# Attention on VectorE: the row maxima of the next pair placed ahead of the even tile's sums

### What does this kernel compute?

```python
q = (query @ Wq.T + bq).reshape(B, T, H, D).transpose(0, 2, 1, 3)
k = (key @ Wk.T + bk).reshape(B, S, H, D).transpose(0, 2, 1, 3)
v = (value @ Wv.T + bv).reshape(B, S, H, D).transpose(0, 2, 1, 3)
scores = jnp.einsum('bhtd,bhsd->bhts', q, k) * scale
scores = scores + attn_mask[None, None, :, :]
...
scores = scores + spatial_bias + directional_bias
probs = jax.nn.softmax(scores, axis=-1)
out = jnp.einsum('bhts,bhsd->bhtd', probs, v)
out = out.transpose(0, 2, 1, 3).reshape(B, T, E)
return out @ Wo.T + bo
```

### What does the change do?

In VectorE's loop over pairs the two calls of `maximum` move up, from between the even tile's `concat` and `residual` to a place directly behind `evacuate`. All other engines' lists, and every instruction, stay as they are.

```diff
                         evacuate(a, cg + 1)
                     elif a == 1:
                         early(NEXT[a], 0)
+                    if w < 7:
+                        maximum(even + 2)
+                        maximum(odd + 2)
                     if w:
                         residual(a, odd - 2)
                     if w == 7 and a in ROUTED_AFTER:
                         statistics(ROUTED_AFTER[a], 2)
                     concat(a, even)
                     if w == 7 and a in ROUTED_AFTER:
                         choose(ROUTED_AFTER[a], 0)
-                    if w < 7:
-                        maximum(even + 2)
-                        maximum(odd + 2)
                     residual(a, even)
                     concat(a, odd)
                     if w < 3:
```

### What does the profiler show before the change?

How to read it: one execution, slowest core, us unless ns; L and a number is a source line. 1 busy time by engine, 2 the same in 40 slices (tenths; PEclk the granted TensorE clock), 3 DMA queues, 4 the chain that set the end, 5 groups by cost and what they waited for, 6 DMA issues and landing times.

```text
span 647.5 us, 14411 instructions
## 1 busy us (share of the span) xinstructions
PE 516.2 (80%) x4945; PEld 386.6 (60%) x4945; DVE 377.1 (58%) x1105; ACT 282.8 (44%) x586; POOL 353.4 (55%) x373
## 2 busy tenths in 40 slices
PE   4699977745999578969988898598888888599980
PEld 2487867523777446747877566377677555366650
DVE  4568888593444477647776335656877673144433
ACT  2355644113333122337775344567765241155540
POOL 2858663561444342288965224678974277255550
PEclk9779998556999669969997599779998897699995
DMA  7490000173111690000000000447540012223217
GB/s 196 95 263 2 2 3 6 33 152 79 53 53 30 172 177 13 1 1 3 3 2 2 1 2 1 66 66 121 79 66 3 9 60 79 54 70 78 75 46 194
DMA packets 87201, 38.99 MB, mean 60 GB/s; under 512 B 48357, under 2 KB 84388, under 8 KB 87131
## 3 DMA queue, kind: packets, MB, share of 16 engines
q1 hardware_dynamic: 78299, 29.61, 21.6%
q0 software_dynamic: 3584, 6.36, 3.1%
q10 hardware_dynamic: 5248, 2.11, 1.9%
HBM read 28.99 MB, written 10.11 MB: 60 GB/s over the span
## 4 chain that ended last, share of the span: by engine, by line
PE 52%; issue 12%; DVE 10%; POOL 8%; ACT 8%; DMA 7%; SPq 3%; POOLq 0%; ACTq 0%; DVEq 0%
PE psS L926 6%; PE psT L368 5%; PE psC L949 5%; PE psO L734 4%; PE psL L368 4%; PE psS L693 3%; PE psC L734 3%; PE psS L844 3%; ACT pT L1131 3%; PE psT L860 3%; PE psS L710 2%; PE psQ L680 2%; POOL work L1397 2%; POOL dispatched L1498 2%; PE psO L368 2%
## 5 line engine op out<-in xcount | busy, mean ns | idle before, releaser
L1397 POOL TENSOR_TENSOR work<-work,mx 128x1024 f32<-128x1024 f32 x48 | 90.5, 1904 | 41.2 <-DVE mx L1661 41.2
L1498 POOL DMA_INDIRECT results<-work x64 | 62.2, 971 | 81.0 <-DVE work L1970 62.0
L1131 ACT ACTIVATE pT<-psT 128x512 f32<-128x512 f32 x96 | 53.0, 595 | 32.9 <-PE psT L368 32.9
L368 PE MATMUL psT<-first_tab,work 128*128 128x128 f32 x384 | 58.0, 301 | 8.9 <-ACT work L1124 8.8
L926 PE MATMUL psS<-expert_w,xnF 128*128 x128 | 59.2, 545 | 0.0
L368 PEld LDWEIGHTS psT<-first_tab,work 128*128 128x128 f32 x384 | 49.5, 157 | 15.0 <-ACT work L1124 11.3
L1124 ACT ACTIVATE work<-work 128x1024 f32<-128x1024 f32 x48 | 50.9, 1061 | 15.3 <-POOL work L1397 15.2
L1498 POOL DMA_INDIRECT dispatched<-pay,slot x48 | 47.6, 992 | 17.4 <-issue 13.5
L1661 DVE TENSOR_REDUCE mx<-work 128x16 f32<-128x1024 f32 x48 | 56.1, 1209 | 0.2
L949 PE MATMUL psC<-expert_w,hT 128*128 (+1 forms) x352 | 53.9, 287 | 1.7 <-DVE work L1970 1.7
L949 PEld LDWEIGHTS psC<-expert_w,hT 128*128 128x128 f32 (+1 forms) x352 | 44.6, 192 | 6.5 <-issue 2.8
(11 more groups left out here) (322 smaller groups left out, 1224.1 us busy)
## 6 DMA issues: line engine op xcount, KB each, us to landing
pay<-in_fside_Bx16xSxS SPq DMA_DIRECT2D x32, 256.0 KB, 5.3
work<-dispatched SPq DMA_DIRECT2D x64, 65.0 KB, 1.9
pay<-results SPq DMA_DIRECT2D x12, 256.0 KB, 4.5
expert_w<-in_L_ffn_W SPq DMA_DIRECT2D x1, 2048.0 KB, 8.7
expert_w<-in_L_ffn_W SPq DMA_DIRECT2D x8, 256.0 KB, 6.5
dispatched<-pad_row SPq DMA_DIRECT2D x17, 65.0 KB, 2.8
tok_in<-batch_scratch ACTq DMA_DIRECT2D x2, 512.0 KB, 9.5
results<-work POOLq DMA_INDIRECT x64, 2.3
```

The source lines that it names most:

```text
L368: return nc.tensor.transpose(dst, src, ident[0:k, 0:k])
L1131: act(pT[i % 2][:, 4 * half:4 * half + 4, :].rearrange("p j q -> p (j q)"), psT[:, half, :], ACT.Copy).then_inc(a_pc, 1)
L1397: nc.gpsimd.tensor_tensor(sc[m], sc[m], mx[m][:, :].unsqueeze(2).broadcast_to([P, H, S]), ALU.subtract).then_inc(a_sub, 1)
L1498: nc.gpsimd.indirect_dma_start(dst, bass.IndirectOffsetOnAxis(ap=places, axis=0), src, None, bounds_check=limit, oob_is_err=False).then_in ...
```

### How fast was the old version?

| | before |
|---|---|
| median of 3 runs | 647.09 us (646.66 to 647.86) |
| profiled execution | 649.32 us, span 647.5 us |
| granted TensorE clock, mean | 0.858 |
| PE busy | 516.2 us (80%) |
| DVE busy | 377.1 us (58%) |
| POOL busy | 353.4 us (55%) |
| ACT busy | 282.8 us (44%) |
| the 48 maxima (DVE, L1661) | 56.1 us, 1209 ns each |
| the 48 subtractions (POOL, L1397) | 90.5 us; idle before them 41.2 us, for the maxima |

### What happened to the run time?

Slower: a run takes 3.6% more time than it did.

| | before | changed |
|---|---|---|
| median of 4 runs | 646.92 us (646.66 to 647.86) | 671.14 us (666.87 to 673.26) |
| profiled execution: span | 647.5 us | 670.5 us |
| granted TensorE clock, mean | 0.858 | 0.852 |
| PE busy | 516.2 us | 529.2 us |
| DVE busy | 377.1 us | 373.2 us |

The kernel is slower: ratio 1.0363, 95% interval 1.0326 to 1.0401. The number of instructions is the same, 14411. All ratios leave out the slow executions (over 1.5% above the fastest of the same kernel), so they are not exactly the quotients of the medians beside them.

What follows compares the result with a forecast made beforehand. Where the change acts, TensorE was taken to run in order nearly without a gap, so late VectorE results cost time. About 7.5, 6 and 4 us for the second, third and first attention make 17.5: 647.1 becomes 664.6 us, range 656 to 672.

Steps and rivals of the forecast that it cites:

- Second attention, 1.2 to 1.3 us a pair: Second attention: the even tile's sums end at 314.84, so the transpose of cat comes 1.2 to 1.3 us late.
- Second attention, about 7.5 us over seven pairs, the last two less: Second attention: the delay repeats because the following reading of scores moves too, about 7.5 us over seven pairs.
- Third attention, 0.9 us a pair: Third attention: sums end at 440.05 against a transpose at 439.28, costing 0.9 us a pair.
- About 6 us: Third attention, whole: 0.9 us a pair, with more behind the router's statistics, about 6 us.
- First attention, about 4 us: First attention, whole: late sums delay the output projection, less what the last pair gives back, about 4 us.
- 0.95 us in a pair with layer-norm statistics, 0.1 without: First attention: sums end at 70.38, projection starts at 69.44; 0.95 us in three pairs with statistics, 0.1 without.
- Over 2 us behind the router's statistics: First attention, the pair behind the router's statistics: a loss of over 2 us.
- Up to 1.5 us back in the last pair, where the exponential waits for the subtraction: First attention, last pair: the exponential waits for the subtraction there, and up to 1.5 us come back.
- The other side, 643 us: First attention: earlier exponentials close TensorE's 0.6 us waits, sums' delay hidden; seven pairs give about 4 us; faster 0.04.

### Why was the prediction right, and which terms were not?

**The main cause.** The change made the kernel 24 us slower because VectorE runs its list in order, and two maxima (2.34 us) now stand ahead of the even tile's sums, which TensorE needs soon, while VectorE's idle time ahead of those sums had been only 0.9 us in a steady pair. TensorE's waits for an even tile's `cat` grew from 3.4 to 22.0 us. In the second attention a pair takes 10.00 us instead of 8.80. A kernel in which two reductions without use stood there, and the real maxima stayed behind the sums, had the same 10.00 us a pair and took 1.050 times the kernel before (the change 1.036). With only one of the two maxima moved, a pair took 8.88 us and the kernel 1.005.

Below, a distance is the time from VectorE's first reading of one pair's scores to its first reading of the next pair's; an attention has eight readings and seven distances. The granted clock is given as a share of TensorE's full rate.

**Direction and time: right.** 664.6 us was predicted, 656 to 672, and 671.14 was measured. The measured growth of 24.2 us is 6.7 us more than the forecast of 17.5. The mechanism was right: the sums that TensorE waits for come late by the maxima ahead of them less VectorE's idle time, pair after pair. The total is near the forecast partly by luck, as several terms missed to either side.

**Second attention, 1.2 to 1.3 us a pair: right in the steady pairs.** The transpose of `cat` was to come 1.2 to 1.3 us late, the rest of TensorE's list with it. It came 1.15 us later after the reading of the scores (5.57 us instead of 4.42), and the steady pairs grew by 1.20 us (8.80 to 10.00). That it is TensorE's order that carries the delay on was shown by putting this transpose behind the odd tile's transposes: 9.28 us a pair, so 0.7 of the 1.2 us came back.

**Second attention, about 7.5 us over seven pairs, the last two less: right as a sum, wrong in its parts.** From its first reading of scores to its last it grew by 8.1 us. But the first of the seven pairs did not grow (9.97 to 9.84 us), and the last distance grew most, from 8.12 to 11.52 us. TensorE there, first before, then changed:

```profile
339.36 0.33 PE L368 MATMUL psO<-first_tab,cat 128*128 128x128 f32 x1 [0.69 <-DVE cat L1679]
```

```profile
350.58 0.33 PE L368 MATMUL psO<-first_tab,cat 128*128 128x128 f32 x1 [2.41 <-DVE cat L1679]
...
352.58 1.90 PE L734 MATMUL psC<-vals,pT 128*64 128x18 f32 x32 [0.57 <-ACT pT L1131]
```

TensorE has less to do in this pair, so it waits longer for the late sums: 2.41 us instead of 0.69, or 1.72 of the 3.40 us. The other 1.7 us stand behind this, where the changed kernel ran at the lower of the two clock levels: the 32 products took 1.90 us instead of 1.11.

**Third attention, 0.9 us a pair: right** in the steady pairs, which went from 10.21 and 10.22 to 11.04 and 11.30 us. (The sums were to end at 440.05 us, against a transpose at 439.28. That is 0.77 us; with the 0.1 us from the end of the sums to the transpose it is the 0.9.) "About 6 us" became 7.6 us. Half of that is in its last distance, 7.65 to 11.54 us at a mean granted clock of 0.79 instead of 1.00; in a second profile of the changed kernel, where that clock was 1.00, the distance was 9.84 us.

**First attention, about 4 us: right as a sum, wrong in two terms.** From its third reading of scores to its last it grew by 4.0 us, and with the maxima moved in the first attention alone the kernel took 653.16 us, 4.8 more than before (the interval allows 1.7 to 8.4).

*0.95 us in a pair with layer-norm statistics, 0.1 without.* Two pairs with statistics grew by 1.06 and 0.69 us, and the pair without by 0.68 (8.80 to 9.48 us). So the second size was wrong. The 0.95 had been read from rows of this very pair without statistics (the residual at 66.65 us, the projection's weights at 69.44), and for the 0.1 no reason was given.

*Over 2 us behind the router's statistics.* It was 1.77 us, from 7.71 to 9.48. VectorE's timeline there, first before, then changed:

```profile
88.11 0.28 DVE L1687 TENSOR_TENSOR x<-x,psC 128x128 f32<-128x128 f32 x1
...
88.67 0.79 DVE L1677 TENSOR_TENSOR cat<-psO,rsum 64x128 f32<-64x128 f32 x2
89.48 2.35 DVE L1661 TENSOR_REDUCE mx<-work 128x16 f32<-128x1024 f32 x2
91.86 0.29 DVE L1687 TENSOR_TENSOR x<-x,psO 128x128 f32<-128x128 f32 x1
92.07 0.25 DVE L1669 RECIPROCAL rsum<-psC 128x16 f32<-128x16 f32 x1
```

```profile
87.46 2.35 DVE L1661 TENSOR_REDUCE mx<-work 128x16 f32<-128x1024 f32 x2
89.73 0.28 DVE L1687 TENSOR_TENSOR x<-x,psC 128x128 f32<-128x128 f32 x1
...
90.20 0.78 DVE L1677 TENSOR_TENSOR cat<-psO,rsum 64x128 f32<-64x128 f32 x2
92.01 0.29 DVE L1687 TENSOR_TENSOR x<-x,psO 128x128 f32<-128x128 f32 x1 [1.03 <-PE psO L752]
93.06 0.26 DVE L1669 RECIPROCAL rsum<-psC 128x16 f32<-128x16 f32 x1 [0.77 <-PE psC L734]
```

Before, VectorE took the maxima exactly while TensorE made the projection and the odd tile's products, and never idled. Now both wait in turn: VectorE has nothing to do for 1.03 + 0.77 = 1.80 us. TensorE's mean granted clock was also lower here (0.82 instead of 1.00), but that is not the cause: the pair without statistics, at a clock of 1.00, has the same two waits (1.03 and 0.76 us) and the same 9.48 us.

*Up to 1.5 us back in the last pair, where the exponential waits for the subtraction.* This step failed. TensorE's two waits for the exponential, 1.30 us at its start and 2.34 behind it, were indeed gone, but TensorE waited 2.49 us for `cat`, where it had not waited before, and ran at a lower clock (0.76 instead of 0.87 over 13 to 14 us). From the reading of the scores to the transposes behind this pair it took 9.76 us instead of 9.16. So nothing came back.

**Missing from the sum: the stretches between the attentions, and busy time of TensorE.** Outside the distances the spans differ by 6.9 us, inside them by 16.1. Of what lies outside, the forecast had counted one pair for each attention and nothing else. The stretches between the last reading of one attention and the first of the next (the last pairs of the first are in them), and the third attention, before and changed (start:end, length, busy us of PE, PEld, DVE, ACT, POOL with their instructions, granted clock, DMA share, GB/s):

```profile
93.16:277.53 184.37, 142.88 (x967) 106.42 (x967) 109.61 (x356) 54.99 (x111) 76.48 (x84) 0.81 0.32 68
343.59:406.52 62.93, 54.15 (x405) 39.86 (x404) 27.25 (x87) 27.02 (x45) 21.70 (x23) 0.80 0.00 1
...
406.52:484.64 78.12, 61.83 (x915) 51.02 (x916) 55.69 (x125) 52.99 (x105) 62.75 (x38) 0.90 0.53 82
```

```profile
94.17:282.35 188.18, 144.50 (x967) 108.25 (x966) 108.36 (x356) 54.43 (x110) 73.69 (x81) 0.80 0.31 66
356.49:421.48 64.99, 55.44 (x405) 41.09 (x405) 27.25 (x88) 27.02 (x45) 21.02 (x22) 0.79 0.00 1
...
421.48:507.15 85.67, 67.55 (x914) 54.68 (x915) 53.95 (x126) 53.09 (x105) 65.83 (x42) 0.84 0.49 75
```

The second stretch is 2.1 us longer, and that goes with the change: 64.9 to 65.5 us in the five profiles of kernels with two reductions ahead of the sums in the second attention, 62.3 to 63.5 in the three with one or none. The 3.8 us of the first stretch are not explained. It took 185.1 to 191.1 us in the other profiles, and 188.6 with only one maximum moved, a kernel as a whole just 0.5% slower than the one before.

TensorE's busy time grew by 13.0 us at the same 4945 matmuls. It is not all the clock: a steady pair of the second attention, at a clock of 1.00 in both kernels, went from 8.22 to 8.44 us of busy time. But the clock was lower too, and that is no accident of one execution: on the one chip where both kernels ran several times, the changed kernel had a mean clock of 0.844 in 4 runs and the kernel before one of 0.863 in 7.

In one place the lower clock goes with the waits in every profile. In the last distance of the second attention the mean granted clock was 1.00 in the three kernels in which TensorE had idled 0.69 to 1.28 us for the even tile's `cat` (the kernel before, one maximum moved, the maxima moved in the first attention alone). It was 0.69 to 0.81 in the four profiles in which TensorE had idled 2.28 to 2.41 us: two of the changed kernel, one with the useless reductions, one with the residual ahead of the maxima. With the transpose of `cat` moved back, after 1.39 us, it was 0.84. The Trainium skill, page "TensorE: Matmul & The Clock Gate", section "Part 1: The HAM clock gate (the "warmup" mystery)", says that the engine is clocked at half or full rate by how busy it has lately been; this place agrees with it. Other stretches do not follow the waits so plainly: the first attention of the changed kernel had more of them than before and a mean clock of 0.96 instead of 0.89, because of its first two distances (0.99 and 0.85, before 0.75 and 0.67). How much of the 13.0 us the waits caused is open.

**The other side, 643 us.** The earlier exponential did close TensorE's waits for it, from 8.8 to 2.6 us. That mechanism exists, and in the first attention as said: four waits of 0.6 us are gone there, and the two longer ones around the last pair, 1.30 and 2.34. It was worth 6.2 us, more than the 4 said; it was outweighed by the 18.6 us more that TensorE waited for the even tile's `cat`. Even with one maximum moved, where those waits fell to 2.5 us as well, the kernel was not faster than before: the waits for `cat`, 6.1 us in all before, were 11.2 us there.

### What carries over to other kernels?

On an engine that works in order, work may be moved ahead of a result that another engine waits for only as far as the idle time in front of that result reaches: here 0.9 us of idle took one maximum of 1.2 us at nearly no cost and not two of 2.3 us. Look also at what the moved work ran beside: the maxima had filled VectorE's wait for TensorE's projection and next products, and VectorE idled there afterwards. When an in-order neighbour has work that doesn't need the late result, ask whether it can go ahead of the wait; here that gave back 0.7 of 1.2 us a pair. And where TensorE has least to do, as in the last pairs of a loop, expect the late result to cost more, not less.

### What did the runs show of the hardware?

The mean granted clock of one and the same kernel, the one before, ranged from 0.850 to 0.878 between 19 executions on one chip; the slowest of them, 656.52 us, had 0.850, and the fastest, 641.42 us, had 0.875. A line through the 19 points falls by about 3.9 us for each 0.01 of clock. Single steady periods, on the other hand, repeated to 0.01 us between executions (10.00 or 10.01 us in two profiles of the changed kernel). So the period of a steady pair, read from the trace, tells small differences apart where whole times do not. Other stretches do not repeat like this: the first two distances of the first attention together took 26.07 us in one profile of the changed kernel and 29.57 us in another.
